# A decoder block on eight cores: score operands of three products in 48 rows, copied in 1 KB pieces, and the order of the first copies and loads

## The chip, the cores and the metric

One Trainium2 chip, eight cores. Each core runs the same program on two of the sixteen batches and holds all the weights. The metric is the device time of the slowest core in microseconds, as the median of several runs. The profile below is of one execution, on its slowest core.

## What is computed

```python
x = layernorm(x + differential_attention(x))       # 16 heads, two softmaxes of 256x256 each
x = layernorm(x + cross_attention(x, ctx))         # on channels: 16 heads of 512x512
x = layernorm(x + ffn(x))                          # ternary weights, 512 -> 2048 -> 512
# attention 1, for head h:
p1 = softmax(q1 @ k1.T * hd**-0.5); p2 = softmax(q2 @ k2.T * hd**-0.5)       # hd = 16
attn = p1 @ v - lambda_full * (p2 @ v);  attn = attn * rms(attn) * w * (1 - LAMBDA_INIT)
# attention 2:  q = Wq x + bq, k = Wk c + bk, v = Wv c + bv;  softmax(q.T k / 4) v
```

x and ctx are 16 x 256 x 512 in fp32. The FFN's weights are rounded to -1, 0 or 1 times a mean. The fp32 operands are carried as a high and a low fp16 half.

## The kernel before

**Stages and batches.** A core takes batch 0 and 1 through stage 1 (self-attention, 32 score matrices of 256 x 256 each), then both through stage 2 (cross-attention, 16 heads of 512 x 512), then the FFN. `PHASES` lists them as (0,1), (1,1), (0,2), (1,2). A phase has 8 groups, and each group's scores are computed twice.

**Names of the steps.**
- W i scales weight piece i on ScalarE (ACT, L783, to wa_h or wx_h) and makes its low half on VectorE (DVE, L1062). W_X is the four weights of stage 2 (wx), W_O the output projection of stage 1, loaded by `load_weights`.
- XT loads x transposed into `stage` (L494); XS makes its high half fx_h on ACT (L809) and XSL the low half fx_l on DVE (L1001). XC loads the context into the same `stage` (L507), CS and CSL split it (ctx_h, L809; ctx_l, L1003).
- QKP is the q and k product on TensorE (PE, L570), QK and QKL its halves (qk_h L816, qk_l L1007). VVP, VV, VVL are the same for v.
- OPS (L545) moves the halves into the score operands: 16 rows of `q_op` or `k_op` for each copy, on the DMA queue of SyncE (SP). An operand holds 4 such row blocks for q (h, l, h, l) and for k (h, l, l, h), so a product over 64 rows is the sum of all four products of halves. Rows 64 to 95 are zeros, and rows 96 and 97 hold the two halves of minus the row's maximum in q and -1 in k. An OPS step makes four copies; a half of a phase has two steps (k, then q), the whole phase 16 copies of 128 KB.
- A (L643, L648) multiplies q by k over `ROWS_A` = 96 rows, and DVE reduces its maximum (L1107, L1110). TM splits it (L1114, L1115), T transposes it on PE (L655), DVE copies it to mrow (L1124) and SP sends it into the last rows of q_op (L550).
- S (L666, L671) multiplies k by q over `ROWS_B` = 98 rows, so that the maximum is subtracted; ACT takes the exponential (L860), GpSimd (POOL) the low half of the probabilities (SUB, L925), and PE multiplies by the values (AV, L702, sixteen small products for each chunk).
- UGP and DN are the FFN's products (L744, L760). UGP begins with a product of one column (L580), and each part of DN after the first with one over 64 rows and one column (L757). WD loads pieces of the FFN's weights (L523), four at a time, for WA (absolute sums, L790) and WQ (rounding, L800, L1081).

**What sets the order.** Each engine runs its instructions in a fixed order: `timed_steps` gives each step a time from the table `TIMES`, `LAG` shifts kinds on single engines, and `ORDER` sorts by the sum. Steps of an engine are never reordered at run time; an instruction that waits on a semaphore holds all behind it. This also goes for SP, which issues every load and copy through one DMA queue. The loads of W_O and wx stand inside the step XT of batch 0, and XC follows XS by its time.

**Before the scores.** POOL fills the constant rows at the start (L913), one after another. PE's first A waits for `s_rows`, for the copies of the first half (`ops_in[0]`), and stands in PE's order behind VVP.

Of the kernel before, what the change touches and what calls it, by code (L numbers as in the profile page):

```python
# [33 lines left out]
SCALE = HD ** -0.5  # L34
W_UP = 256.0
P_SHIFT = 32.0
ROWS_A = 96
ROWS_B = 98
GROUPS = 8
GCOLS = 1024  # L40
CHUNK = 1024
# [22 lines left out]

TIMES = {
# [32 lines left out]
        "SUB": 0.28, "R1B": 0.05, "FV": 1.92, "LN1S": 0.31, "LN2S": 0.04,  # L99
    },  # L100
    "sp": {
        "T": 1.51, "WD": 1.31, "OPS": -0.84, "XC": -0.28,
    },
}

# [1 line left out]
def timed_steps():  # L107
# [9 lines left out]
        at(tm["W"] + tm["W step"] * i, ("W", i))  # L117
    at(tm["W X"], ("W", W_X))
    at(tm["W O"], ("W", W_O))
    for i in range(STAGES):  # L120
        at(tm["WD"], ("WD", i))
    for b in range(NB):
        at(tm["XT 1"] if b else -20, ("XT", b))
        at(tm[f"XS {b}"], ("XS", b), ("XSL", b), ("XC", b))
        at(tm[f"CS {b}"], ("CS", b), ("CSL", b))
        at(tm[f"LOADX {b}"], ("LOADX", b))

# [160 lines left out]
def decoder_kernel(nc, xT, x, ctx_in, wa, wx, w_ffn, sub_w, lam_in, b_qk, b_v, b_o, out):  # L288
    ctx = ExitStack()
    with ctx:  # L290
# [118 lines left out]
        xt_in = Signal(sem("xt_in"), keys("sp", "XT"), 16)  # L409
        ctx_loaded = Signal(sem("ctx_loaded"), keys("sp", "XC"), 16)  # L410
        x_in = [Signal(sem(f"x_in{b}"), [("LOADX", b)], 16) for b in range(NB)]
        ops_in = [Signal(sem(f"ops_in{i}"), [s for s in keys("sp", "OPS") if s[3] == i], 64) for i in range(2)]
        max_in = [Signal(sem(f"max_in{i}"), [s for s in keys("sp", "T") if s[3] % NG == i], 16) for i in range(NG)]
        stored = Signal(sem("stored"), keys("sp", "FN"), 16)
        a_full = Signal(sem("a_full"), RING_A)
# [39 lines left out]
        def wa_columns(i):  # L455
# [2 lines left out]
                return slice(i * 2 * D, (i + 1) * 2 * D)  # L458
            return slice((i - KB + 2) * KB * D, (i - KB + 3) * KB * D)

        def token_block(m, tb):

            return m[:, :].rearrange("p (k t) -> p k t", k=KB)[:, :, tb * P:(tb + 1) * P]
# [17 lines left out]
        def _(sp):  # L481
# [4 lines left out]
            def step(s):  # L486
                kind = s[0]
                if kind == "XT":
# [6 lines left out]
                    if b == 0:  # L495
                        for i in range(1, W_O):
                            load_weights(i)
                        sp.dma_start(sub_sb, sub_w).then_inc(s_const, 16)
                        sp.dma_start(b_qk_sb, b_qk).then_inc(s_const, 16)
                        sp.dma_start(b_o_sb, b_o).then_inc(s_const, 16)  # L500
                        sp.dma_start(bv_row[:, :], b_v.partition_broadcast(P)).then_inc(s_const, 16)
                        sp.dma_start(lam_sb[:, :], lam_in.partition_broadcast(P)).then_inc(s_const, 16)
                        load_weights(W_O)
                        sp.dma_start(wx_raw, wx).then_inc(s_w[W_X], 16)
                elif kind == "XC":
                    sp.wait_ge(x_lo.sem, x_lo.at(("XSL", s[1])))
                    sp.dma_start(stage.rearrange("p (k t) -> p k t", k=TB),  # L507
# [17 lines left out]
                elif kind == "OPS":  # L525

                    b, st, i, which = s[1:]
                    at = PHASES.index((b, st))
                    if at > 0:
                        pb, pst = PHASES[at - 1]  # L530
                        last = ("S", pb, pst, (i + 1) * CHUNKS[pst] // 2 - 1, 1)
                        sp.wait_ge(scores_full.sem, scores_full.at(last))
                    if st == 1:
                        sp.wait_ge(qk_lo.sem, qk_lo.at(("QKL", b, 2 * i + 1)))
                    elif which == 1:
                        sp.wait_ge(ctx_lo.sem, ctx_lo.at(("K2L", b, i)))
                    else:
                        sp.wait_ge(lo_done.sem, lo_done.at(("Q2L", b, i)))
                    op = k_op if which else q_op
                    for r, half in enumerate((qk_h, qk_l, qk_l, qk_h) if which else (qk_h, qk_l, qk_h, qk_l)):  # L540
                        if st == 1:
                            src = half[:, i * 1024:(i + 1) * 1024].rearrange("p (c w t) -> p c w t", c=2, w=2)[:, :, which, :]
                        else:
                            src = half[:, which * 1024 + i * 512:which * 1024 + (i + 1) * 512]
                        sp.dma_start(op[16 * r:16 * r + 16, i * 4096:(i + 1) * 4096], src).then_inc(ops_in[i].sem, 16)  # L545
                elif kind == "T":

                    g = s[3]
                    sp.wait_ge(a_free.sem, a_free.at(s))
                    sp.dma_start(q_op[96:98, g * GCOLS:(g + 1) * GCOLS], mrow[:, g % NG, :]).then_inc(max_in[g % NG].sem, 16)  # L550
                elif kind == "FN":
                    b, tb = s[1:]
                    sp.wait_ge(f_out.sem, f_out.at(s))
                    sp.dma_start(out[b, tb * P:(tb + 1) * P, :], xr[b][:, tb, :]).then_inc(stored.sem, 16)
# [7 lines left out]
        def _(pe):  # L562
# [19 lines left out]
            def step(s):  # L582
# [49 lines left out]
                elif kind == "A":  # L632
# [2 lines left out]
                    a_slot(s)  # L635
                    half = A_ITEMS[st] * GROUPS // 2
                    if b == 0 and st == 1 and i == 0:
                        pe.wait_ge(s_rows, 3 + NB)
                    if i % half == 0:
                        pe.wait_ge(ops_in[i // half].sem, ops_in[i // half].at(("OPS", b, st, i // half, 0)))  # L640
                    if st == 1:
# [129 lines left out]
        def _(act):  # L771
            def step(s):
# [37 lines left out]
                elif kind == "QK":  # L810
                    b, j = s[1:]
                    act.wait_ge(full.sem, full.at(("QKP", b, j, 1)))
                    if b > 0 and j % 2 == 0:
                        moved = ops_in[j // 2]
                        act.wait_ge(moved.sem, moved.at(("OPS", b - 1, 1, j // 2, 0)))
                    act.activation(qk_h[:, j * 512:(j + 1) * 512], bank(("QKP", b, j, 0)), ACT.Copy, scale=1 / W_UP)\  # L816
                        .then_inc(x_hi.sem, 1)
                elif kind == "VV":
                    b, tb = s[1:]
# [81 lines left out]
        def _(pool):  # L901
# [5 lines left out]
                pool.affine_select(out=m[:, :], in_=m[:, :], compare_op=ALU.not_equal, fill=1.0, base=0,  # L907
                                   pattern=[[-1, P]], channel_multiplier=1).then_inc(s_pool, 1)

            for n, (rows, value) in enumerate([(q_op[64:96, :], 0.0), (k_op[64:96, :], 0.0), (k_op[96:98, :], -1.0)]  # L910
                                              + [(v[:, :, 64:65], 1.0) for v in v1] + [(neg_half, -0.5)]):
                pool.wait_ge(*((s_rows, n) if n else (s_pool, 3)))
                pool.memset(rows, value).then_inc(s_rows, 1)  # L913
            pool.wait_ge(s_rows, 4 + NB)
            pool.wait_ge(s_const, 80)
            pool.tensor_scalar(sub_s, sub_sb, W_UP * (1.0 - LAMBDA_INIT), None, ALU.mult).then_inc(s_pool, 1)

# [33 lines left out]
        def _(dve):  # L951
# [43 lines left out]
            def low_half(kind, s):  # L995
                rest = s[1:]
                own = (kind, *rest)
                if kind in ("XS", "CS", "QK", "VV"):
# [3 lines left out]
                    elif kind == "CS":  # L1002
                        dve.tensor_tensor(ctx_l[:, :], stage, ctx_h[:, :], ALU.subtract).then_inc(x_lo.sem, 1)  # L1003
                    elif kind == "QK":
                        b, j = rest
                        cols = slice(j * 512, (j + 1) * 512)
                        dve.scalar_tensor_tensor(out=qk_l[:, cols], in0=bank(("QKP", b, j, 0)), scalar=1 / W_UP,  # L1007
                                                 in1=qk_h[:, cols], op0=ALU.mult, op1=ALU.subtract).then_inc(qk_lo.sem, 1)
                    else:
                        b, tb = rest  # L1010
                        rows = slice(tb * HEADS, (tb + 1) * HEADS)
                        dve.scalar_tensor_tensor(out=v1[b][:, rows, 0:32],
                                                 in0=bank(("VVP", b, tb, 0)).rearrange("p (h e) -> p h e", e=32),
                                                 scalar=1 / W_UP, in1=v1[b][:, rows, 32:64], op0=ALU.mult, op1=ALU.subtract)\
                            .then_inc(vv_lo.sem, 1)
# [267 lines left out]
```

## Time and profile before

| what | value |
|---|---|
| runs shown | 512.22 us median of 3 (511.94 to 512.5) |
| profiled execution | 515.8 us; span of its slowest core 514.0 |
| spans of the eight cores | 499.5 to 514.0 us |
| mean granted clock of TensorE on the slowest core | 0.810 of full speed |
| PE busy, DVE busy | 362.0 us (70%), 366.5 us (71%) |
| ACT busy, POOL busy | 225.1 us (44%), 244.3 us (48%) |
| the chain that ended last | DVE 34%, PE 33%, issue 14%, DMA 7%, POOL 5%, ACT 4% |

The span is the time from the first to the last instruction of the core. Busy time is that in which at least one instruction of an engine runs. The chain is followed back from the last instruction, at each step to what released it; "issue" in it is time for which the profile shows no cause.

### The profile page before, as it was taken

The numbers are of one execution on the slowest core, as the hardware profiler recorded it, in microseconds if no ns is written. First come the engines' busy times: TensorE is split into PE (matmuls) and PEld (weight loads), VectorE is DVE, ScalarE is ACT, GpSimd is POOL, SyncE is SP. The second block draws the span as 40 slices with busy tenths as digits, with TensorE's granted clock in tenths as the row PEclk, the third lists the DMA queues.
The fourth block names the chain that finished last, engine by engine and source line by source line (L and its number), as shares of the span: only waits on it lengthen the run. The fifth ranks groups of instructions, "written<-read, shape, count | busy, mean of one in ns | idle before, by whom it ended". The sixth has DMA issues, their size and how long they took to land.

```text
span 514.0 us, 8389 instructions; the slowest of 8 cores (499.5 to 514.0 us)
## 1 busy us (share of the span) xinstructions
PE 362.0 (70%) x3226; PEld 217.1 (42%) x3226; DVE 366.5 (71%) x625; ACT 225.1 (44%) x413; POOL 244.3 (48%) x134
## 2 busy tenths in 40 slices
PE   0943377487567666774866945667798978998995
PEld 0721146364344332242323512333366656547862
DVE  2524947656785978989799899888889864066643
ACT  3330338546464435062345645555355536503420
POOL 9800424706552356055456468665566646910000
PEclk9985559789679967565776967766789989999999
DMA  8796264943950232621211192265100000000001
GB/s 228 244 115 81 82 219 153 189 176 80 233 207 22 82 83 41 85 81 42 70 51 49 47 195 84 83 89 158 42 2 3 2 1 2 1 22 22 1 3 41
DMA packets 24520, 43.84 MB, mean 85 GB/s; under 512 B 3232, under 2 KB 15648, under 8 KB 24096
## 3 DMA queue, kind: packets, MB, share of 16 engines
q1 hardware_dynamic: 24480, 43.30, 34.9%
q8 instruction: 26, 0.43, 0.3%
q14 instruction: 14, 0.11, 0.1%
HBM read 33.72 MB, written 1.05 MB: 68 GB/s over the span
## 4 chain that ended last, share of the span: by engine, by line
DVE 34%; PE 33%; issue 14%; DMA 7%; POOL 5%; ACT 4%; SPq 1%; POOLq 0%; DVEq 0%; ACTq 0%
DVE mcol L1110 8%; PE ps_f L570 7%; PE ps_f L744 5%; DVE w L1081 5%; POOL area_prob L925 4%; DMA area_ops<-qk_l 3%; DMA area_act<-in_w_ffn 3%; PE ps_a L648 3%; PE ps_v L702 2%; PE ps_a L760 2%; PE ps_s L671 2%; PE ps_s L744 2%; PE ps_a L744 2%; DVE mcol L1107 2%; PE ps_s L570 2%
## 5 line engine op out<-in xcount | busy, mean ns | idle before, releaser
L925 POOL TENSOR_TENSOR area_prob<-area_prob 128x1024 f16<-128x1024 f32 x96 | 198.7, 2085 | 114.8 <-ACT area_prob L860 114.5
L860 ACT ACTIVATE area_prob<-ps_s 128x512 f32<-128x512 f32 x192 | 105.7, 601 | 44.4 <-PE ps_s L671 41.4
L1110 DVE TENSOR_REDUCE mcol<-ps_a 128x1 f32<-128x512 f32 x128 | 83.7, 680 | 5.0 <-PE ps_a L648 4.9
L648 PE MATMUL ps_a<-area_ops 96*128 96x512 f16 x128 | 62.3, 503 | 17.4 <-DMA area_ops<-qk_l 8.7
L702 PEld LDWEIGHTS ps_v<-values,area_prob 128*128 128x128 bf16 (+1 forms) x1536 | 60.4, 103 | 26.9 <-ACT sums L869 8.2
L702 PE MATMUL ps_v<-values,area_prob 128*128 128x33 f16 (+1 forms) x1536 | 62.5, 191 | 5.4 <-ACT sums L869 3.7
L1107 DVE TENSOR_REDUCE mcol<-ps_a 128x2 f32<-128x512 f32 x64 | 42.5, 682 | 30.7 <-PE ps_a L643 30.5
L671 PE MATMUL ps_s<-area_ops 98*128 98x512 f16 x128 | 57.5, 455 | 6.8 <-ACT area_prob L860 6.8
L643 PE MATMUL ps_a<-area_ops 96*128 96x256 f16 x128 | 30.3, 334 | 27.3 <-DMA area_ops<-qk_l 20.4
L934 POOL TENSOR_TENSOR rrms<-msq,small 128x8 f32<-128x8 f32 x8 | 13.5, 1692 | 61.1 <-DVE msq L1153 61.1
L1081 DVE SCALAR_TENSOR_TENSOR w<-area_act,small,w 128x1024 fp8e4<-128x1024 f32 x24 | 39.1, 1630 | 1.0 <-ACT w L800 1.0
L655 PE MATMUL ps_a<-ident,mhl 128*16 128x128 f16 x32 | 7.9, 248 | 40.7 <-DVE mhl L1115 40.5
L869 ACT ACTIVATE sums<-ps_v 128x260 f32<-128x260 f32 (+1 forms) x48 | 19.0, 396 | 40.0 <-PE ps_v L702 39.9
L744 PE MATMUL ps_f<-fx_l,w 128*128 128x256 f16 x144 | 34.6, 284 | 0.0
L744 PE MATMUL ps_f<-fx_h,w 128*128 128x256 f16 x144 | 34.5, 283 | 0.0
L666 PE MATMUL ps_s<-area_ops 98*128 98x256 f16 x128 | 27.2, 311 | 9.9 <-ACT area_prob L860 6.5
L790 ACT ACTIVATE area_act<-area_act 128x1024 f32<-128x1024 f32 x24 | 25.5, 1063 | 18.6 <-DMA area_act<-in_w_ffn 18.6
L800 ACT ACTIVATE w<-area_act,small 128x1024 fp8e4<-128x1024 f32 x24 | 27.7, 1153 | 0.0
L648 PEld LDWEIGHTS ps_a<-area_ops 96*128 96x128 f16 x128 | 13.6, 107 | 33.4 <-DVE mcol L1110 19.2
L643 PEld LDWEIGHTS ps_a<-area_ops 96*128 96x128 f16 x128 | 11.7, 111 | 35.8 <-issue 21.1
L655 PEld LDWEIGHTS ps_a<-ident,mhl 128*16 128x16 f16 x32 | 2.8, 86 | 55.3 <-issue 35.5
L938 POOL TENSOR_TENSOR rstd<-var,small 128x1 f32<-128x1 f32 x8 | 7.4, 922 | 38.4 <-DVE var L970 38.4
(197 smaller groups left out, 732.7 us busy)
## 6 DMA issues: line engine op xcount, KB each, us to landing
area_act<-in_w_ffn SPq DMA_DIRECT2D x48, 512.0 KB, 4.0
area_ops<-qk_h SPq DMA_DIRECT2D x32, 128.0 KB, 5.2
area_ops<-qk_l SPq DMA_DIRECT2D x32, 128.0 KB, 5.7
area_prob<-in_wa SPq DMA_DIRECT2D x4, 512.0 KB, 9.0
hid<-in_xT SPq DMA_DIRECT2D x2, 512.0 KB, 4.8
area_prob<-in_wa SPq DMA_DIRECT2D x1, 1024.0 KB, 14.0
area_act<-in_wa SPq DMA_DIRECT2D x1, 1024.0 KB, 18.4
area_act<-in_wx SPq DMA_DIRECT2D x1, 1024.0 KB, 25.1
```

The lines of the kernel that those rows point to most:

```text
L570: last = pe.matmul(dst, a, c, start=k == 0 and j == 0, stop=k == n - 1 and j == 2)
L643: last = pe.matmul(bank_a(s)[:, tb * T:(tb + 1) * T], q_op[0:ROWS_A, i * T + tb * P:i * T + tb * P + P], k_op[0:ROWS_A, i * T:(i + 1) * T] ...
L648: last = pe.matmul(bank_a(s), q_op[0:ROWS_A, i * P:(i + 1) * P], k_op[0:ROWS_A, h * D:(h + 1) * D], start=True, stop=True)
L671: last = pe.matmul(bank(s), k_op[0:ROWS_B, h * D + kb * P:h * D + kb * P + P], q_op[0:ROWS_B, h * D:(h + 1) * D], start=True, stop=True)
L702: last = pe.matmul(ps_v[:, r * width:(r + 1) * width], part[:, col:col + P], rhs, start=start, stop=True, skip_group_check=True)
L744: last = pe.matmul(bank(s)[:, w * T:(w + 1) * T], w8[:, w, k * E + e * P:k * E + e * P + P], half[:, k * T:(k + 1) * T], start=k == 0 and ...
L800: act.activation(w8[:, w, piece * WCOLS:(piece + 1) * WCOLS], w_stage[n % STAGES], ACT.Sign, bias=half_sc[:, w:w + 1], saturate=False).the ...
L860: act.activation(prob32[t % N32][:, half * BANK:(half + 1) * BANK], bank(s), ACT.Exp, scale=SCALE)\
L925: pool.tensor_tensor(prob_lo[t % NPL], prob32[t % N32], prob_hi[t % N32], ALU.subtract)\
L1081: dve.scalar_tensor_tensor(out=dst, in0=w_stage[i % STAGES], scalar=half_sc[:, w:w + 1], in1=dst, op0=ALU.is_gt, op1=ALU.min, saturate=Fal ...
L1107: dve.tensor_reduce(mcol[:, g % NG, 2 * n:2 * n + 2], bank_a(s).rearrange("p (t k) -> p t k", t=TB), AX.X, ALU.max).then_inc(a_free.sem, 1)
L1110: dve.tensor_reduce(mcol[:, g % NG, n:n + 1], bank_a(s), AX.X, ALU.max).then_inc(a_free.sem, 1)
```

## The change

- The score operands have three row blocks in place of four: q (h, l, h), k (h, h, l). The product of the two low halves is left out. The maximum's rows are 48 and 49, `ROWS_A` is 48, `ROWS_B` 50. An OPS step makes three copies in place of four.
- In stage 1, `heads_pair` makes ACT and DVE write the halves of q and k so that what goes into one partition's run is 512 neighbouring fp16 numbers (1 KB) in place of two runs of 256. In stage 2 the runs were 1 KB already.
- POOL fills one area, `k_op[32:50]` with -1, in place of three. SP waits for it before the first copy into k_op.
- A step LWO of its own loads W_O, by its time behind the six copies of the first half; the load of wx comes before them. XC of batch 0 has a time of its own and stands behind the next three copies.
- XS of batch 0 comes before the first weight piece on ACT.

```diff
-ROWS_A = 96
-ROWS_B = 98
+ROWS_A = 48
+ROWS_B = 50
...
-    ..., "XS 0": -12.54,
+    ..., "XS 0": -14.1, "XC 0": -8.2, "XC 1": 0.86, "LWO": -8.3,
...
-        "T": 1.51, "WD": 1.31, "OPS": -0.84, "XC": -0.28,
+        "T": 1.51, "WD": 1.31, "OPS": -0.84, "XC": 0,
...
+    at(tm["LWO"], ("LWO",))
...
-        at(tm[f"XS {b}"], ("XS", b), ("XSL", b), ("XC", b))
+        at(tm[f"XS {b}"], ("XS", b), ("XSL", b))
+        at(tm[f"XC {b}"], ("XC", b))
...
+        def heads_pair(m, j):
+
+            return m[:, j // 2 * 1024:(j // 2 + 1) * 1024].rearrange("p (w c t) -> p c w t", w=2, c=2)[:, j % 2, :, :]
...
-                        load_weights(W_O)
                         sp.dma_start(wx_raw, wx).then_inc(s_w[W_X], 16)
+                elif kind == "LWO":
+                    load_weights(W_O)
...
-                    op = k_op if which else q_op
-                    for r, half in enumerate((qk_h, qk_l, qk_l, qk_h) if which else (qk_h, qk_l, qk_h, qk_l)):
...
+                        src = half[:, i * 1024 + which * 512:i * 1024 + (which + 1) * 512] if st == 1 else \
+                            half[:, which * 1024 + i * 512:which * 1024 + (i + 1) * 512]
                         sp.dma_start(op[16 * r:16 * r + 16, i * 4096:(i + 1) * 4096], src).then_inc(ops_in[i].sem, 16)
+
+                    if which and at == 0 and i == 0:
+                        sp.wait_ge(s_rows, 1)
+                    for r, half in enumerate((qk_h, qk_h, qk_l) if which else (qk_h, qk_l, qk_h)):
+                        place(k_op if which else q_op, r, half)
...
-            for n, (rows, value) in enumerate([(q_op[64:96, :], 0.0), (k_op[64:96, :], 0.0), (k_op[96:98, :], -1.0)]
+            for n, (rows, value) in enumerate([(k_op[32:50, :], -1.0)]
```

SP's queue at the start of the program, before. `wa` in area_act is W_O, `wx` the weights of stage 2, `ctx_in` the context, the rows with qk the copies (OPS), the row with mrow the first transfer of maxima (T):

```order
L484 DMA area_act<-in_wa 128x2048
L504 DMA area_act<-in_wx 128x2048
L507 DMA hid<-in_ctx_in 128x2x512
L545 DMA area_ops<-qk_h 16x16x256
L545 DMA area_ops<-qk_l 16x16x256 x2
L545 DMA area_ops<-qk_h 16x16x256 x2
L545 DMA area_ops<-qk_l 16x16x256
```

and of the change, up to the first transfer of maxima:

```order
L509 DMA area_act<-in_wx 128x2048
L549 DMA area_ops<-qk_h 16x8x512 x2
L549 DMA area_ops<-qk_l 16x8x512
L549 DMA area_ops<-qk_h 16x8x512
L549 DMA area_ops<-qk_l 16x8x512
L549 DMA area_ops<-qk_h 16x8x512
L490 DMA area_act<-in_wa 128x2048
L549 DMA area_ops<-qk_h 16x8x512 x2
L549 DMA area_ops<-qk_l 16x8x512
L514 DMA hid<-in_ctx_in 128x2x512
```

The six copies of the first half now stand between the load of wx and that of W_O, and the context's load behind nine copies; three more copies and the first mrow follow it.

ACT's order at the start, before (wa_h is a weight piece's high half, fx_h that of x):

```order
L783 ACT_TABLE_LOAD
L783 ACTIVATE wa_h<-area_prob 128x1024 x2
L809 ACTIVATE fx_h<-hid 128x1024
L783 ACTIVATE wa_h<-area_prob 128x1024
L816 ACTIVATE qk_h<-ps_s 128x512
```

and of the change:

```order
L818 ACT_TABLE_LOAD
L818 ACTIVATE fx_h<-hid 128x1024
L792 ACTIVATE wa_h<-area_prob 128x1024 x3
L825 ACTIVATE qk_h<-ps_s 128x2x256
```

x's high half has moved from behind two weight pieces to the front. On DVE its low half now stands behind one weight piece in place of two.

PE's order is the same before and after, apart from the rows of the operands. A piece of it in stage 2, of the change (ps_a is A, ps_s is S, ps_v is AV):

```order
L711 MATMUL ps_v<-values,area_prob 128x33 x16
L680 MATMUL ps_s<-area_ops 128x512
L657 MATMUL ps_a<-area_ops 128x512
L680 MATMUL ps_s<-area_ops 128x512
L657 MATMUL ps_a<-area_ops 128x512
L711 MATMUL ps_v<-values,area_prob 128x33 x16
```

The products of the operands' rows stand in short runs between the sixteen products over 128 rows. Nothing moved here; over the whole program such a run ends in other work 127 times and begins behind it 124 times.

## Rows read from the trace of the kernel before

**Rows 1.** Chain of waits in the head: start us, us, what

```profile
30.33 14.47 DMA area_ops<-qk_l
...
44.93 0.60 PE ps_a L643 x2
...
48.45 1.13 DVE ctx_l L1003
49.58 0.12 DVE mrow L1124
```

**Rows 2.** SP's timeline: start us, us, engine, line, op, out<-in

```profile
7.82 0.61 SPq L504 DMA_DIRECT2D area_act<-in_wx  x1
13.71 0.39 SPq L507 DMA_DIRECT2D hid<-in_ctx_in  x1
22.76 0.72 SPq L545 DMA_DIRECT2D area_ops<-qk_h  x1
```

**Rows 3.** DMA issues of wx, the context and xT: KB, us to landing

```profile
area_act<-in_wx SPq DMA_DIRECT2D x1, 1024.0 KB, 25.1
...
hid<-in_ctx_in SPq DMA_DIRECT2D x1, 512.0 KB, 22.3
...
hid<-in_xT SPq DMA_DIRECT2D x1, 512.0 KB, 6.5
```

**Rows 4.** Windows: stretch, us, busy of each engine, PEclk, DMA share, GB/s

```profile
20.00:22.00 2.00, 2.00 (x21) 1.79 (x19) 1.33 (x2) 0.92 (x3) 2.00 (x1) 1.00 0.96 285
26.00:36.00 10.00, 5.79 (x30) 2.65 (x27) 2.81 (x5) 1.82 (x3) 0.00 (x0) 0.97 0.95 111
...
126.00:134.00 8.00, 4.51 (x64) 3.04 (x62) 7.12 (x18) 5.54 (x12) 2.07 (x2) 0.81 1.22 119
209.00:216.00 7.00, 4.12 (x9) 0.80 (x9) 6.89 (x15) 0.00 (x0) 0.00 (x0) 0.50 1.10 131
```

**Rows 5.** Timelines of ACT, DVE and POOL in the head

```profile
5.98 1.06 ACT L783 ACTIVATE wa_h<-area_prob 128x1024 f16<-128x1024 f32 x1 [3.96 <-DMA area_prob<-in_wa]
...
11.19 1.04 ACT L809 ACTIVATE fx_h<-hid 128x1024 f16<-128x1024 f32 x1
...
31.83 0.61 ACT L821 ACTIVATE values<-ps_s 128x512 f16<-128x512 f32 x1 [1.98 <-PE ps_s L570]
...
12.46 1.22 DVE L1001 TENSOR_TENSOR fx_l<-hid,fx_h 128x1024 f16<-128x1024 f32 x1
...
2.07 20.87 POOL L913 MEMSET area_ops<- 32x8192 f16 x3
```

**Rows 6.** Timelines of PE and ACT where they stop for the DMA

```profile
103.05 0.59 PE L643 MATMUL ps_a<-area_ops 96*128 96x256 f16 x2 [7.23 <-DMA area_ops<-qk_l]
...
137.56 1.06 ACT L790 ACTIVATE area_act<-area_act 128x1024 f32<-128x1024 f32 x1 [6.03 <-DMA area_act<-in_w_ffn]
```

**Rows 7.** PE's timeline around a product of 64 rows

```profile
498.55 0.38 PE L760 MATMUL ps_a<-w,wa_l 128*128 128x512 fp8e4 x1
498.86 0.17 PE L757 MATMUL ps_a<-ident 64*128 64x1 f16 x1
498.97 0.39 PE L760 MATMUL ps_a<-w,wa_h 128*128 128x512 fp8e4 x1
```

**Rows 8.** PE's timeline between two UGP, where 96, 98 and 128 rows alternate

```profile
387.37 0.38 PE L648 MATMUL ps_a<-area_ops 96*128 96x512 f16 x1
387.59 0.56 PE L702 MATMUL ps_v<-values,area_prob 128*128 128x33 f16 x16
387.99 0.38 PE L671 MATMUL ps_s<-area_ops 98*128 98x512 f16 x1
...
388.79 0.18 PE L580 MATMUL ps_f<-ident 128*128 128x1 f16 x1 [0.20 <-DVE hid L1208]
```

**Rows 9.** Chain of waits from 366 to 447 us, first and last such step

```profile
372.49 0.45 PE ps_v L702 x16
...
446.64 0.43 PE ps_s L671 x2
```

More of the change, by code:

```diff
@@ L411, in decoder_kernel @@
         x_in = [Signal(sem(f"x_in{b}"), [("LOADX", b)], 16) for b in range(NB)]
-        ops_in = [Signal(sem(f"ops_in{i}"), [s for s in keys("sp", "OPS") if s[3] == i], 64) for i in range(2)]
+        ops_in = [Signal(sem(f"ops_in{i}"), [s for s in keys("sp", "OPS") if s[3] == i], 48) for i in range(2)]
         max_in = [Signal(sem(f"max_in{i}"), [s for s in keys("sp", "T") if s[3] % NG == i], 16) for i in range(NG)]
@@ L538, in step, with place @@
                         sp.wait_ge(lo_done.sem, lo_done.at(("Q2L", b, i)))
-                    op = k_op if which else q_op
-                    for r, half in enumerate((qk_h, qk_l, qk_l, qk_h) if which else (qk_h, qk_l, qk_h, qk_l)):
[L541 to L544, printed above, removed]
+                    def place(op, r, half):
+                        src = half[:, i * 1024 + which * 512:i * 1024 + (which + 1) * 512] if st == 1 else \
+                            half[:, which * 1024 + i * 512:which * 1024 + (i + 1) * 512]
                         sp.dma_start(op[16 * r:16 * r + 16, i * 4096:(i + 1) * 4096], src).then_inc(ops_in[i].sem, 16)
+                    if which and at == 0 and i == 0:
+                        sp.wait_ge(s_rows, 1)
+                    for r, half in enumerate((qk_h, qk_h, qk_l) if which else (qk_h, qk_l, qk_h)):
+                        place(k_op if which else q_op, r, half)
                 elif kind == "T":
@@ L549, in step @@
                     sp.wait_ge(a_free.sem, a_free.at(s))
-                    sp.dma_start(q_op[96:98, g * GCOLS:(g + 1) * GCOLS], mrow[:, g % NG, :]).then_inc(max_in[g % NG].sem, 16)
+                    sp.dma_start(q_op[48:50, g * GCOLS:(g + 1) * GCOLS], mrow[:, g % NG, :]).then_inc(max_in[g % NG].sem, 16)
                 elif kind == "FN":
@@ L637, in step @@
                     if b == 0 and st == 1 and i == 0:
-                        pe.wait_ge(s_rows, 3 + NB)
+                        pe.wait_ge(s_rows, 1 + NB)
                     if i % half == 0:
@@ L815, in step @@
                         act.wait_ge(moved.sem, moved.at(("OPS", b - 1, 1, j // 2, 0)))
-                    act.activation(qk_h[:, j * 512:(j + 1) * 512], bank(("QKP", b, j, 0)), ACT.Copy, scale=1 / W_UP)\
+                    act.activation(heads_pair(qk_h, j), bank(("QKP", b, j, 0)).rearrange("p (w t) -> p w t", w=2), ACT.Copy,
+                                   scale=1 / W_UP)\
                         .then_inc(x_hi.sem, 1)
@@ L913, in _ @@
                 pool.memset(rows, value).then_inc(s_rows, 1)
-            pool.wait_ge(s_rows, 4 + NB)
+            pool.wait_ge(s_rows, 2 + NB)
             pool.wait_ge(s_const, 80)
@@ L1005, in low_half @@
                         b, j = rest
-                        cols = slice(j * 512, (j + 1) * 512)
-                        dve.scalar_tensor_tensor(out=qk_l[:, cols], in0=bank(("QKP", b, j, 0)), scalar=1 / W_UP,
-                                                 in1=qk_h[:, cols], op0=ALU.mult, op1=ALU.subtract).then_inc(qk_lo.sem, 1)
+                        dve.scalar_tensor_tensor(out=heads_pair(qk_l, j),
+                                                 in0=bank(("QKP", b, j, 0)).rearrange("p (w t) -> p w t", w=2), scalar=1 / W_UP,
+                                                 in1=heads_pair(qk_h, j), op0=ALU.mult, op1=ALU.subtract).then_inc(qk_lo.sem, 1)
                     else:
```

2 rows, old and new, of the table TIMES are left out of this document.

## The prediction

> **What bounds the kernel now.** I read the chain of waits first, then SP's own timeline, then the landing times, then the list of waits by engine. In the head of the program the chain holds its longest single piece: 14.47 us in which TensorE has nothing to do and the copies that build the score operands are under way. The first score product starts at 44.93 us, ctx_l is made at 48.45, the first row of maxima is copied for its transfer at 49.58 [rows 1]. SP issued the loads of wx and of the context at 7.82 and 13.71, before the first copy at 22.76 [rows 2], and they landed 25.1 and 22.3 us after their issue, at 32.9 and 36.0 [rows 3]. So the copies stand in one queue behind loads that no engine needs yet. The DMA engines are near full all the while: 285 GB/s with loads alone, 111 with loads and 512-byte pieces mixed, 119 with 512-byte pieces, 131 with 1 KB pieces [rows 4]. Further on no single engine bounds: every engine works in a fixed order, the chain passes between DVE and PE, and two more stops come from the copies: PE waits 7.23 us until 103.05 for operands, and ACT 6.03 until 137.56 for a weight piece that was issued behind eight copies [rows 6].
>
> **The change part by part.** Durations are of the profiled execution, 515.8 us long (span 514.0); the median of the runs shown is 512.2, so I subtract from both.
>
> *x scaled first.* xT lands at 1.19 + 6.5 = 7.7 us [rows 3]; ACT scaled it only at 11.19, behind the second weight piece, and DVE ended its low half at 12.46 + 1.22 = 13.7 [rows 5]. Now: ACT 7.7 to 8.8 for x, to 9.8 for the first weights (landed by 5.98), DVE 1.23 for their low half and 1.22 for that of x, which is 12.3. PE starts 1.4 us earlier, and the q and k halves too: the first copy goes out at 21.4 in place of 22.76. The first half of the weights is now 4 us later than it was, which costs nothing, since x's low half still comes after it.
>
> *Fewer and longer copies, ahead of the two loads.* Eight copies of 128 KB for a half become six. By rows 4 a copy takes 131 KB / 119 = 1.10 us in 512-byte pieces and 1.00 in 1 KB pieces; all sixteen copies of the head had 512-byte pieces, the twelve now have 1 KB. The first six need six issues of about 0.65 us and 6.0 us of the DMA engines, so they land near 29.5. PE ends the v product that stands before the scores at 31.8 [rows 5], now 30.4. The first score product moves from 44.9 to about 30.5, by 14.4 us.
>
> That is not the gain, because of **what is late next**. DVE's order is: four maxima, their split, the context's low half, and only then the copy of the maxima that SP must send before any S product. The context is now loaded behind six copies, W_O and three more copies. Its landing by the sum of prices: six copies 6.0, W_O 1.05 MB at 285 GB/s 3.7, three copies 3.0, the context 0.52 MB 1.8, together 14.5 from 21.4, plus one or two for what is left of wx, 37 to 38. By the mixed rate of 111 GB/s for the same 2.75 MB it is 25 us, so 46. I take 39, near the first, since the 1 KB pieces and the smaller number of copies speak for it. Then ACT 1.05, DVE 1.2, and the maxima are copied at 41.4 in place of 49.58. **Start: -8.1 us**, with ends of -14.4 (the context lands by 33) and about -1 (lands at 46). W_O lands behind the first copies, near 31 to 35; its low half is worked on by DVE only after the second x, near 50, so it costs nothing in any of these cases.
>
> *The later copies.* At 95.9 PE stops for the first half of batch 1: eight copies with a weight piece between them. Two fewer and 1 KB pieces take 8 x 1.10 - 6 x 1.00 = 2.8 us off the queue. The stop of 7.23 shrinks by 2.8. The weight piece behind the eight copies at 124 to 130 lands 2.8 earlier, and ACT with it. **Together -5.6**, ends 0 and -8. In the second stage the pieces were 1 KB already and only two copies of eight go (2.0 us each time); DVE's own work covers its wait there, so I give nothing, and at most 2 if that cover is thin.
>
> *The pad of rows.* 96 and 98 rows become 48 and 50. Rows as such cost no time: a product of 96 rows and 512 columns is followed by the next 0.22 us later, 387.37 to 387.59 [rows 8], as one of 128 rows. POOL fills one area in place of three, 6.9 us in place of 20.9 [rows 5], hidden either way, since its next work waits for the first exponential.
>
> But a product of 64 rows or fewer among products of 128 isn't free. The trace has one such kind, L757 (64 rows, one column): it starts 0.31 after its predecessor of 512 columns, where 0.22 is usual, and the next one starts another 0.11 after it, though one column takes next to nothing [rows 7]. So going in costs 0.09 and coming out about as much, while going from 96 rows to 128 costs nothing: 387.37 to 387.59, and the sixteen AV products to the S behind them, 0.40 for 16 x 0.025 [rows 8]. With 48 and 50 rows every change between score products and other work becomes such a pair; in PE's order there are 127 into other work and 124 back. 251 x 0.09 = 22.6 us is the upper end, nothing the lower, if 48 rows behave as 96. Most of it falls in time in which PE waits anyway: between two pairs of the up and gate product PE does S, A, AV, S, A and then has nothing to do from 387.99 + 2 x 0.22 = 388.43 to 388.79: 0.36 us, just the price of four changes [rows 8]. What counts are the stretches in which the chain itself runs over PE's scores and AV products. From 372 to the end of the scores near 447 it has about 30 changes, in four such stretches [rows 9]; I take as many again in the 300 us before, where DVE holds more of the chain. By that rule the 5.4 stands and by the reading that rows don't matter it is 0.
>
> The Trainium skill also has 512 bytes as enough for full rate ("DMA: Bandwidth & Descriptors", Specifications). By it the longer pieces would give nothing, each later place 2.2 in place of 2.8, and the forecast would be 1.2 us higher; rows 4 show 10%.
>
> **Sum**: -8.1 - 5.6 + 5.4 = -8.3. 515.8 becomes 507.5 and the median 512.2 becomes **503.9 us**.
>
> **Rivals.** (1) *The 64-row changes sit on the path*: one mechanism, PE's drains at the 251 changes. It ends slower than before once over 152 of them count (13.7 / 0.09); with all, 512.2 - 13.7 + 22.6 = 521. For it: PE works 70% of the span. Against: the idle 0.36 above, and DVE, which works 71%. Chance 0.08. (2) *48 rows cost nothing*, or all of it is hidden: 512.2 - 13.7 = 498.5. Against it stands L757. Chance 0.20. (3) *The context takes the place of the copies*: it lands at 44 or later, the start gives 0 to 3 us, and the time is 512.2 - 2 - 5.6 + 5.4 = 510. For it: the mixed rate of rows 4. Chance 0.15. (4) *Fewer rows lower TensorE's granted clock*, so that it stays at the lower of its two levels where it now rises. Against: the rows of before give the same clock to 96-row and 128-row work of like density; even ten more stretches of 3 us at half speed would cost 15 us, giving 519. Chance 0.03. (5) *The order doesn't change as told*: the issue order of SP has the six copies ahead of W_O, so this has no chance. The forecast has 0.54, with 498 to 509 as its own range.
>
> **Range**: 494 (rival 2 with an early context) to 514 (rival 3 with more drains than I count). A measurement of this kernel tells 0.2%, about 1 us. Faster 0.84 (forecast, rival 2, most of rival 3), same 0.06, slower 0.10 (rivals 1 and 4).
>
> **What would show it.** Right: the first A product near 30.5 us; ctx_h on ACT near 39 and the first copy of maxima near 41; the wait at batch 1's first half near 4.5 us; products with 48 rows beginning 0.09 later than their predecessor's columns ask for when that had 128 rows. Wrong: ctx_h at 44 or later (rival 3), S to AV steps with no gap (rival 2), PE's busy share up and DVE's waits for PE longer between 200 and 440 (rival 1), a granted clock well under 0.81 (rival 4).

## The result and the profile after

The changed kernel is **slower by 1.0%**: 518.06 us, the median of 18 runs, against 513.03 for the kernel before on the same chips. The ratio is 1.0096, with a 95% interval of 1.0068 to 1.0125; this and every ratio below leave out the executions in which one die ran visibly slower at a lower clock. The forecast was 503.9, and its range ended at 514.

The first lines of the profile page after, of the execution with a span of 519.4 us:

```profile
PE 407.3 (78%) x3226; PEld 220.2 (42%) x3226; DVE 365.2 (70%) x625; ACT 227.3 (44%) x413; POOL 230.3 (44%) x132
PE 44%; DVE 33%; issue 9%; ACT 4%; DMA 4%; POOL 3%; SPq 1%; POOLq 0%; DVEq 0%; ACTq 0%
```

The number of products is the same, but PE is busy for 407.3 us where it was busy for 362.0, and it holds 44% of the chain of waits (second line). The cores and their granted clock, before (first two lines) and after:

```profile
die 0 (median of its cores): 506.0 us, clock 0.813
die 1 (median of its cores): 508.1 us, clock 0.813
```
```profile
die 0 (median of its cores): 510.5 us, clock 0.760
die 1 (median of its cores): 510.6 us, clock 0.761
```

A clock of 0.813 is a mean of two levels, 2.4 GHz (1.0) and 1.2 GHz (0.5). After the change every core spends more time at the lower one. So two things are to be told apart: products that each take longer at a given level, and more time at the lower level.

**The head did what it was to do, in part.** Chain of waits after, in the same stretch as [rows 1]:

```profile
31.51 9.60 DMA hid<-in_ctx_in
...
41.14 1.06 ACT ctx_h L818
...
42.23 1.22 DVE ctx_l L1013
43.45 0.12 DVE mrow L1134
```

The 14.47 us of copies are gone from the chain. In their place stands the load of the context, as foreseen, and the maxima are copied at 43.45 in place of 49.58. PE's timeline there, with PE's stop for the first half of batch 1, which answers to the first of [rows 6]:

```profile
31.48 0.81 PE L652 MATMUL ps_a<-area_ops 48*128 48x256 f16 x6 [0.45 <-DMA area_ops<-qk_h]
...
43.63 1.20 PE L652 MATMUL ps_a<-area_ops 48*128 48x256 f16 x4 [7.06 <-DVE mrow L1134]
...
95.57 0.38 PE L652 MATMUL ps_a<-area_ops 48*128 48x256 f16 x2 [2.48 <-DMA area_ops<-qk_h]
```

The first score product starts at 31.48 (44.93 before), but the products behind it then wait 7.06 us for mrow, that is, for the context. The stop at batch 1 has shrunk from 7.23 to 2.48, and the stop of ACT for a weight piece from 6.03 to the 2.83 of this row of its timeline:

```profile
127.02 1.06 ACT L799 ACTIVATE area_act<-area_act 128x1024 f32<-128x1024 f32 x1 [2.83 <-DMA area_act<-in_w_ffn]
```

**The rows of the operands.** PE's timeline after in stage 2, first in a stretch at full clock, then in one at half clock:

```profile
404.20 0.38 PE L657 MATMUL ps_a<-area_ops 48*128 48x512 f16 x1
404.51 0.57 PE L711 MATMUL ps_v<-values,area_prob 128*128 128x33 f16 x16
405.01 0.39 PE L680 MATMUL ps_s<-area_ops 50*128 50x512 f16 x1
405.24 0.38 PE L657 MATMUL ps_a<-area_ops 48*128 48x512 f16 x1
405.55 0.18 PE L589 MATMUL ps_f<-ident 128*128 128x1 f16 x1
```
```profile
368.25 0.19 PE L589 MATMUL ps_f<-ident 128*128 128x1 f16 x1
...
372.55 0.60 PE L657 MATMUL ps_a<-area_ops 48*128 48x512 f16 x1
373.08 0.64 PE L711 MATMUL ps_v<-values,area_prob 128*128 128x33 f16 x16
373.65 0.60 PE L680 MATMUL ps_s<-area_ops 50*128 50x512 f16 x1
374.05 0.63 PE L657 MATMUL ps_a<-area_ops 48*128 48x512 f16 x1
374.62 0.19 PE L589 MATMUL ps_f<-ident 128*128 128x1 f16 x1
```

The clock of these two stretches (columns as in [rows 4]):

```profile
368.30:374.60 6.30, 6.30 (x39) 3.16 (x38) 4.93 (x9) 2.48 (x4) 3.77 (x2) 0.50 0.01 3
404.00:405.50 1.50, 1.50 (x21) 0.66 (x20) 0.88 (x3) 1.42 (x4) 0.36 (x1) 1.00 0.00 0
```

Read starts, not durations. At full clock A to AV is 0.31 (404.20 to 404.51) where [rows 8] show 0.22, and AV to S 0.50 where they show 0.40. Each change costs 0.09 to 0.10, as L757 foretold. At half clock A to AV is 0.53, where 512 columns take 0.43 (run 6 below shows such a step): a change costs about 0.10 there. Over all eight cores the medians of such steps with 48 rows lie 0.08 to 0.10 above those of the kernel before at full clock, and 0.10 to 0.14 above them at half clock. The steps to and from T, which the count of 127 and 124 in "The change" leaves out, hardly grew (S to T 0.31 before and 0.32 after, T to A 0.15 in both).

### The profile page after: what moved, and what is told of

Its sections match the earlier page's. It is cut to its first block, busy times and chain, and to the rows that moved or that the text cites. A ratio compares the mean times of both kernels' runs of the same rounds, so it can differ in the third digit from the quotient of the medians.

```text
span 519.4 us, 8372 instructions; the slowest of 8 cores (506.9 to 519.4 us)
## 1 busy us (share of the span) xinstructions
PE 407.3 (78%) x3226; PEld 220.2 (42%) x3226; DVE 365.2 (70%) x625; ACT 227.3 (44%) x413; POOL 230.3 (44%) x132
## 4 chain that ended last, share of the span: by engine, by line
PE 44%; DVE 33%; issue 9%; ACT 4%; DMA 4%; POOL 3%; SPq 1%; POOLq 0%; DVEq 0%; ACTq 0%
PE ps_f L579 8%; PE ps_f L753 7%; DVE mcol L1120 6%; PE ps_v L711 5%; PE ps_s L680 4%; PE ps_a L657 4%; DVE w L1091 4%; PE ps_a L769 2%; PE ps_a L753 2%; PE ps_s L753 2%; DVE mcol L1117 2%; DVE mhl L1125 2%; PE ps_s L579 2%; DVE mhl L1124 2%; DMA hid<-in_ctx_in 2%
## 5 line engine op out<-in xcount | busy, mean ns | idle before, releaser
L657 PE MATMUL ps_a<-area_ops 48*128 48x512 f16 x128 | 67.0, 539 | 11.8 <-DVE mcol L1120 7.7
L711 PEld LDWEIGHTS ps_v<-values,area_prob 128*128 128x128 bf16 (+1 forms) x1536 | 55.9, 105 | 40.1 <-issue 26.1
L680 PE MATMUL ps_s<-area_ops 50*128 50x512 f16 x128 | 63.6, 504 | 5.6 <-ACT area_prob L870 5.6
L652 PE MATMUL ps_a<-area_ops 48*128 48x256 f16 x128 | 30.9, 336 | 17.6 <-DVE mcol L1117 7.6
L753 PE MATMUL ps_f<-fx_l,w 128*128 128x256 f16 x144 | 41.3, 319 | 0.0
L753 PE MATMUL ps_f<-fx_h,w 128*128 128x256 f16 x144 | 41.2, 318 | 0.0
L675 PE MATMUL ps_s<-area_ops 50*128 50x256 f16 x128 | 29.6, 337 | 5.3 <-ACT area_prob L870 5.1
L657 PEld LDWEIGHTS ps_a<-area_ops 48*128 48x128 f16 x128 | 13.7, 108 | 31.2 <-DVE mcol L1120 17.2
L896 ACT ACTIVATE tanh_b<-ps_f,small 128x256 f32<-128x256 f32 x18 | 8.5, 474 | 38.9 <-PE ps_f L753 38.9
L1216 DVE SCALAR_TENSOR_TENSOR hid<-tanh_b,ps_f 128x256 f32<-128x256 f32 x18 | 7.5, 419 | 24.7 <-ACT tanh_b L896 24.6
```

Of the source, the lines that this page charges most:

```text
L652: last = pe.matmul(bank_a(s)[:, tb * T:(tb + 1) * T], q_op[0:ROWS_A, i * T + tb * P:i * T + tb * P + P], k_op[0:ROWS_A, i * T:(i + 1) * T] ...
L657: last = pe.matmul(bank_a(s), q_op[0:ROWS_A, i * P:(i + 1) * P], k_op[0:ROWS_A, h * D:(h + 1) * D], start=True, stop=True)
L675: last = pe.matmul(bank(s)[:, kb * T:(kb + 1) * T], k_op[0:ROWS_B, m * T + kb * P:m * T + kb * P + P], q_op[0:ROWS_B, m * T:(m + 1) * T], ...
L680: last = pe.matmul(bank(s), k_op[0:ROWS_B, h * D + kb * P:h * D + kb * P + P], q_op[0:ROWS_B, h * D:(h + 1) * D], start=True, stop=True)
L711: last = pe.matmul(ps_v[:, r * width:(r + 1) * width], part[:, col:col + P], rhs, start=start, stop=True, skip_group_check=True)
L753: last = pe.matmul(bank(s)[:, w * T:(w + 1) * T], w8[:, w, k * E + e * P:k * E + e * P + P], half[:, k * T:(k + 1) * T], start=k == 0 and ...
```

## The experiments

"Ratio" is to the kernel before, timed on the same chip: runs 1 to 4 on one chip, runs 5 to 12 on a second. The ratios have intervals of 0.003 to 0.006 to each side, so a difference of two of them is uncertain by about 0.005. First three that take the change apart.

**1. The order alone**, on the kernel before:

```
+ "XS 0": -14.1, "XC 0": -8.2, "XC 1": 0.86, "LWO": -8.3,
+ elif kind == "LWO": load_weights(W_O)
```

> Before with the order alone: x scaled first, wx loaded before the copies, W_O behind the eight copies of the first half, the context behind twelve. Rows, row blocks and 512-byte pieces are those of before. Theory (the new order gains at the start, the rows lose later): first S product 2 to 5 us earlier, granted clock as before (0.81), time 0.985 to 0.995 of before. Rival (the order gains nothing because the context is late): ratio 0.998 to 1.005.

Measured: ratio 0.9993 [0.9958, 1.0028], clock medians as before. Nothing was gained, so the expectation missed. Its chain:

```profile
31.95 11.82 DMA hid<-in_ctx_in
43.80 1.06 ACT ctx_h L812
44.89 1.23 DVE ctx_l L1006
46.11 0.12 DVE mrow L1127
```

The context lands at 43.77 on this core, behind twelve copies of 512-byte pieces and W_O, where before it landed at 36.0. The first score product comes 7.4 us earlier than before on the median core, the first S no earlier (49.1 against 48.9): the context's later place in the queue takes back what the earlier copies win.

**2. The rows alone**: three blocks and 48/50 rows, the order and the pieces of before.

```
- ROWS_A = 96, ROWS_B = 98; four copies an operand
+ ROWS_A = 48, ROWS_B = 50; three copies an operand
```

> Before with the rows alone: three row blocks, 48 and 50 rows, three copies in place of four; order and 512-byte pieces of before. Theory (every change between products of up to 64 rows and of 128 rows costs TensorE time): 251 changes more, PE busy up by some 40 us, mean granted clock 0.76, time 1.01 to 1.025 of before. Rival (the order of the loads is what costs): 0.99 to 1.00, clock 0.81.

Measured: 1.0200 [1.0149, 1.0252], clock 0.733 to 0.763 by core, PE busy 402.3. The rows alone make it slower by 2%, although two copies of eight go with them. PE's busy time is up by 40.3, as expected.

**3. The changed kernel, its rows filled up to 96 and 98** with zeros (and -1 in the rows of the maxima). Order, copies and pieces are those of the change:

```
- ROWS_A = 48; ROWS_B = 50
+ ROWS_A = 96; ROWS_B = 98
- (k_op[32:50, :], -1.0)
+ (area_ops[32:64, :], 0.0), (area_ops[64:96, :], 0.0), (k_op[96:98, :], -1.0)
```

> The changed kernel with the pad of rows put back: three row blocks in rows 0 to 47, zeros in 48 to 95, the maximum in rows 96 and 97, products over 96 and 98 rows. Copies, 1 KB pieces and order are those of the change. Theory (changes of the row mode): clock back to 0.81, PE busy near 362 us, time 0.975 to 0.99 of before, so 1.5 to 3% under the changed kernel. Rival (something else of the change costs, such as the late context or the copies): 1.00 to 1.01 of before.

Measured: 0.9818 [0.9779, 0.9857]. With the added rows, which compute nothing, the change is a gain of 1.8%; without them it is a loss of 1.0%. The rows cost 0.0278 of 512.2, 14.2 us, the largest effect of this study.

```profile
PE 360.6 (72%) x3226; PEld 217.7 (43%) x3226; DVE 365.2 (73%) x625; ACT 225.3 (45%) x413; POOL 244.6 (49%) x134
DVE 36%; PE 33%; issue 14%; POOL 6%; DMA 5%; ACT 4%; SPq 2%; POOLq 0%; DVEq 0%; ACTq 0%
```

PE is busy 46.7 us less than with 48 rows, and DVE holds the larger part of the chain again.

**4 and 5. Where is the step?** The kernel before with A alone over 64, or 66, of its 96 rows (rows from 64 on are zeros in A):

```
- ROWS_A = 96
+ ROWS_A = 64        (in run 5: 66)
```

> Before with one constant: the A products over 64 rows in place of 96 (the rows left out are zeros, so every sum is the same); S stays at 98 rows. 297 changes between 64-row and wider products more than before, with everything else as before. Theory (changes of the row mode): clock 0.74 to 0.77, time 1.015 to 1.035 of before, each change 0.09 us or more. Rival (the change lost by its copies or order): 0.998 to 1.002.

> Before with the A products over 66 rows in place of 96 (the rows left out are zeros). A third fewer rows at work in A, as in the run with 64, but none of the changes between 64-row and wider products. Theory (it is the change of row mode, not the number of rows): granted clock 0.80 to 0.82, time 0.997 to 1.003 of before. Rival (fewer rows at work lower the granted clock by themselves): clock 0.77 to 0.79, 1.01 or more.

Measured: 64 rows 1.0170 [1.0112, 1.0228], PE busy 399.0; 66 rows 1.0035 [0.9993, 1.0077], PE busy 371.3. Two rows make 1.3% of difference. So there is a step between 64 and 66 rows, and the 48-row form is not special. The clock of run 4 (first two lines) and run 5:

```profile
die 0 (median of its cores): 513.9 us, clock 0.772
die 1 (median of its cores): 514.7 us, clock 0.778
```
```profile
die 0 (median of its cores): 509.9 us, clock 0.789
die 1 (median of its cores): 508.2 us, clock 0.786
```

The expectation for 66 rows missed in its clock: 0.79 is below the 0.813 of before, with no row-mode change added. What that clock costs here is not resolved, since the interval of 1.0035 includes 1. And run 4 lies below run 5 again, with two rows of zeros fewer in A: the changes bring a lower clock with them, besides the 0.09 to 0.14 that each takes.

**6. The changed kernel over 66 and 68 rows**, to weigh the step against the clock:

```
+ ROWS_A = 66; ROWS_B = 68
+ (area_ops[32:64, :], 0.0), (q_op[64:68, :], 0.0), (k_op[64:68, :], -1.0)
+ sp.dma_start(q_op[66:68, ...], mrow[...])
```

> The changed kernel with A over 66 rows and S over 68, the rest of the 66 filled with zeros; order and copies as changed. It has the 64 changes per core of the kernel before, since no product but T's is below 65 rows. Theory 1 (the changes of row mode cost the time, at full and half clock alike): close to the kernel with 96 and 98 rows, ratio to before 0.980 to 0.992, TensorE busy near 365 us, granted clock 0.79 to 0.82. Theory 2 (fewer rows lower the granted clock, and that is the cost): most of the way to the changed kernel, ratio 1.000 to 1.010, clock near 0.77, busy near 380 us or more. Both in parts: between, with the clock near 0.79.

Measured: 0.9912 [0.9879, 0.9945]: between the two theories. Cores, and PE's timeline at half clock and at full clock:

```profile
die 0 (median of its cores): 504.6 us, clock 0.769
die 1 (median of its cores): 503.9 us, clock 0.774
```
```profile
366.91 0.63 PE L657 MATMUL ps_a<-area_ops 66*128 66x512 f16 x1
367.34 0.21 PE L589 MATMUL ps_f<-ident 128*128 128x1 f16 x1
...
406.77 0.38 PE L657 MATMUL ps_a<-area_ops 66*128 66x512 f16 x1
406.99 0.56 PE L711 MATMUL ps_v<-values,area_prob 128*128 128x33 f16 x16
407.40 0.38 PE L680 MATMUL ps_s<-area_ops 68*128 68x512 f16 x1
407.61 0.38 PE L657 MATMUL ps_a<-area_ops 66*128 66x512 f16 x1
408.20 0.18 PE L589 MATMUL ps_f<-ident 128*128 128x1 f16 x1 [0.20 <-DVE hid L1218]
```

The steps are 0.43 at half clock and 0.22 and 0.41 at full clock: no change costs anything. All the same the clock is 0.77, nearer to the 0.76 of 48 rows than to the 0.816 of 96. So the cost has two parts: **96 to 66 rows lowers the granted clock and costs 0.0094 (4.8 us, uncertain by 2.6); 66 to 48 rows brings the changes and costs 0.0184 (9.4 us, uncertain by 2.2).** The second part is not the changes' own time alone: the clock falls further in it, from 0.77 to 0.76, by the changes as in runs 4 and 5, and possibly by the 18 rows fewer, which no run separates.

**7. More rows.** Run 9 below, with S over all 128 rows, the added ones zeros in q and -1 in k:

```
- ROWS_B = 98
+ ROWS_B = 128
+ (area_ops[64:128, :], 0.0), (k_op[96:128, :], -1.0)
```

> The fastest kernel so far (96 and 98 rows, the context's load behind six copies), with S over all 128 rows, rows 98 to 127 filled with zeros and -1. Nothing is computed by the added rows. Theory 1 (more rows raise the granted clock, as 96 to 66 lowered it from 0.81 to 0.77): clock 0.83 to 0.85 where 98 rows gave 0.814 to 0.832, ratio to before 0.962 to 0.970. Theory 2 (the effect of rows ends below 96, or it comes by A alone): clock 0.815 to 0.832, ratio 0.968 to 0.976 as at 98 rows.

Measured: 0.9709 [0.9660, 0.9757]. The clock rose, as theory 1 had it. The time is just outside theory 1's range and inside theory 2's, and within the intervals of run 9's 0.9723.

```profile
die 0 (median of its cores): 491.0 us, clock 0.842
die 1 (median of its cores): 490.5 us, clock 0.838
```

PE is busy 357.0 us there against 358.9. From 0.82 to 0.84 of clock, no gain in time is shown.

**8. The pieces**: run 3 with 512-byte pieces in the first stage.

```
- heads_pair(qk_h, j) ... src = half[:, i * 1024 + which * 512: ...]
+ qk_h[:, j * 512:(j + 1) * 512] ... src = ...rearrange("p (c w t) -> p c w t", c=2, w=2)[:, :, which, :]
```

> The padded version of the changed kernel (0.982 of before) with stage 1's pieces back at 512 bytes. Theory (fewer copies bring most, longer pieces 0.1 us a copy): 0.983 to 0.989. Rival (512 bytes are enough for full rate): 0.982, the first maxima copied at the same time. Second rival (longer pieces bring most): 0.990 or more.

Measured: 0.9897 [0.9849, 0.9946]. By the ratios the 1 KB pieces are worth 0.0079, 4 us of the 9.3 that run 3 gains, but this is uncertain by 0.0062, or 3.2 us. Between the two traces the end of the median core differs by 1.9 us. Fewer copies and the order together bring the rest, and the order alone brought nothing (run 1).

**9 to 11. What is late next in the head.** Run 9 is run 3 with the context's load behind six copies and W_O behind twelve. In run 10 the context is behind all twelve copies, and its low half follows the second copy of maxima on DVE, with W_O behind the first transfer of maxima. Run 11 is run 9 with DVE's low half late.

```
  run 9:  + "XC 0": -8.3, "LWO": -7.5
  run 10: + "XC 0": -7.5, "LWO": -1.5, "CS 0": -0.2
  run 11: + "XC 0": -8.3, "LWO": -7.5, "CS 0": -0.2
```

> The padded version of the changed kernel with the context's load ahead of the second half's copies and W_O behind them, so the context has six copies before it and not nine copies and W_O. Theory (the context's landing at 41 us is what the first transfer of maxima waits for): ctx_h 5 us earlier, first S product 2 to 4 us earlier, time 0.974 to 0.979 of before. Rival (what the chain names is only one of several that come at the same time): no change against 0.982.

> The padded version with the context's low half on VectorE behind the second copy of maxima in place of ahead of the first, the context's load behind all twelve copies, W_O behind the first transfer of maxima. Theory: the first copy of maxima follows the first four reductions, near 35 us, the first S product near 38 to 40 in place of 44.8, and the time is 0.965 to 0.975 of before. Rival (the context or W_O is late at its next reader and takes it back): 0.978 to 0.985.

> As the run with 96 and 98 rows and the context's load behind six copies, and DVE's context residual behind the second maxima copy as well. Theory 1 (what holds the first score product is the context's residual ahead of the maxima copies on DVE): first S 1 to 2 us earlier than 41.1, ratio to before 0.968 to 0.972. Rival (the start is given back before phase (1,1), since the vector product waits for the context's residual then): ratio 0.972 to 0.976, phase (1,1) no earlier than 85.8.

Measured, in this order: 0.9723 [0.9684, 0.9761], 0.9762 [0.9726, 0.9798] and 0.9735 [0.9699, 0.9771]. Run 9's context has landed by 33.9, on ACT's timeline, and is off the chain:

```profile
33.94 1.06 ACT L818 ACTIVATE ctx_h<-hid 128x1024 f16<-128x1024 f32 x1 [1.93 <-DMA hid<-in_ctx_in]
```

Its maxima are copied at 36.67. Going further gives nothing: in run 10 S starts earliest, at 40.1 on the median core, and then the second batch's x is late, in its chain:

```profile
40.84 0.21 DVE mrow L1134
41.05 1.14 DVE ctx_l L1013
42.22 4.02 DMA hid<-in_xT
```

Run 10 lies between its two expectations, and run 11 missed the gain expected of it and fell to its rival. Run 9 beats the kernel before by 2.8% and the changed one by 3.7% (0.9723 / 1.0096).

**12. The same order with 48 and 50 rows**:

```
+ "XC 0": -8.3, "LWO": -7.5
```

> The changed kernel, 48 and 50 rows, with the context's load behind six copies and the output projection's behind twelve. Theory (the order's gain and the rows' cost are independent and add up): the order was worth 0.0095 of the ratio on 96 rows, so 1.0096 less that, 0.997 to 1.004; granted clock near 0.76. Rival (the rows' cost takes the earlier start up, since the earlier start only adds waiting behind DVE): 1.005 to 1.012.

Measured: 0.9998 [0.9971, 1.0026]. Against run 9 the rows cost 0.0275 here, as the 0.0278 against run 3: the two effects add.

## Where the time went, by phase

Starts in us, each the median over the eight cores of one traced execution, worked out from the start times of the products. (b, s) is a batch and a stage.

```
                  first A  first S  A of (1,1)  A of (0,2)  A of (1,2)  last S   end
before              40.9     48.9      97.5        194.7       298.4     439.8   507.1
order alone         33.5     49.1      98.0        194.0       298.9     440.7   508.0
after (48/50)       31.0     44.8      92.5        187.1       294.7     443.2   510.5
66/68 rows          30.7     45.6      93.2        187.9       293.6     436.8   504.0
96/98 rows (run 3)  30.3     44.8      92.3        185.1       288.8     431.2   498.5
run 9               31.0     41.1      85.8        178.9       282.6     424.6   491.9
```

Up to 92 the three forms of rows are within 1 us of each other. From 92 to the last S, 96 rows take 338.9, 66 rows 343.6 and 48 rows 350.7. The steps are 4.7 and 7.1 us; the ratios, which go by the slowest core of many executions, have 4.8 and 9.4. They lie in different places: the first 4.7 mostly before 294 (200.4 against 196.5), the 7.1 mostly behind it, where 48 rows take 148.5 and 66 rows 143.2. The windows of the slowest core show the clock of the two stretches, for 96, 66 and 48 rows:

```profile
95.00:290.00 195.00, 137.24 (x1152) 74.42 (x1152) 163.29 (x288) 91.86 (x176) 96.09 (x55) 0.75 0.34 89
290.00:440.00 150.00, 115.46 (x1259) 70.44 (x1260) 117.13 (x178) 77.03 (x141) 97.95 (x48) 0.85 0.18 49
```
```profile
95.00:290.00 195.00, 147.12 (x1133) 79.03 (x1134) 159.66 (x282) 88.92 (x170) 93.46 (x53) 0.69 0.31 85
290.00:440.00 150.00, 119.23 (x1195) 69.94 (x1195) 117.89 (x177) 80.06 (x143) 96.25 (x47) 0.75 0.21 53
```
```profile
95.00:290.00 195.00, 153.56 (x1151) 74.36 (x1151) 160.53 (x283) 90.51 (x173) 95.37 (x54) 0.70 0.31 87
290.00:440.00 150.00, 125.77 (x1046) 63.94 (x1045) 114.94 (x174) 72.90 (x128) 84.06 (x42) 0.67 0.20 52
```

These are three single cores. Over all eight, the mean clock of the second stretch is 0.86, 0.76 and 0.73, and that of the first 0.75, 0.70 and 0.69. A lower clock does not cost everywhere: behind 290, 66 rows run at 0.76 where 96 have 0.86, and lose 0.8 us.

A period from one up and gate product to the next, with S, A, AV, S, A between, takes 3.43 us at full clock before and with 66 rows, and 3.45 after (medians of 93 to 107 periods wholly at full clock). So the slack of 0.36 that the prediction read in [rows 8] does absorb the four changes there, and 48 rows cost next to nothing as long as the clock is up. At half clock nothing is idle: the period from 368.25 to 374.62 above takes 6.37 with PE busy for 6.30 of 6.30 us. Eight such periods lie wholly at half clock after, over the eight cores, and none in the kernels with 66 or 96 rows or before. Runs 4 and 5 say in part what lowers the clock there: with A over 66 rows it is 0.785 from 290 to 440, with 64 rows 0.758 (means of eight cores), so the changes go with a lower clock. How the clock comes to follow rows and changes stays open.

## Why the prediction was wrong

The sum was -8.1 - 5.6 + 5.4 = -8.3. The runs, as ratios of 512.2 us, give -9.3 for all that is not rows (run 3), +9.4 for 66 rows to 48, which brings the changes of row mode, and +4.8 for 96 rows to 66, which lowers the clock, together +4.9. That is 1.0096. Three steps failed, each by 4 to 5 us: the clock, put at nothing, cost 4.8; the changes, put at 5.4, cost 9.4; the gain, put at 13.7, was 9.3. No one of them alone turns the forecast into a loss.

- **x scaled first, earlier first A**: right. x's high half starts at 8.0 (7.7 forecast) and the first score product at 31.0 on the median core, 31.48 on the slowest (30.5 forecast).
- **Start, -8.1: a term mis-sized, by about 4.** The context landed at 41.1, not at 39, and the maxima were copied at 43.45, not at 41.4. The profiled core 2 had also begun its scores 4.0 us behind the median core (44.9 against 40.9), so a sum made from it overstates. On the median core the first S moved by 4.1 us. The rival that the context takes the copies' place (0.15) asked for a landing at 44 and is met about halfway. Run 9 shows that the load's place decides it: six copies ahead, and not nine and W_O, bring it in by 33.9, and with it a further gain of 0.0095 (0.9818 to 0.9723, uncertain by 0.0055).
- **Later copies, -5.6: right in sum, not place by place.** From the first S to the first A of (0,2), run 3 gains another 5.5 (9.6 less 4.1); one of these is lost again by the end. The forecast had 2.8 at each of two places. On the slowest core the stop at batch 1 came out at 2.48 where 4.4 was expected, but up to the first A of (1,1) the median core gained only 1.1, and 4.4 behind it.
- **Row-mode changes, +5.4: a term mis-sized.** The price, 0.09 at full clock, was right; the Trainium skill's rule ("TensorEngine Tiling (Array Packing)", Key Properties), that a change of mode drains the engine, agrees with every run: 64 rows pay and 66 do not. The count was wrong. 60 of 251 changes on the path were taken, 30 read from 372 to 447 us and as many again for the 300 us before. The measured 9.4 is that of 67 to 104 changes, at 0.14 or 0.09 each, if all of it were their own time. By the starts of S on the median core, 48 rows lose 0.7 us against 66 up to 185. They lose 2.3 from there to 331, 2.8 to 379, and 1.4 behind that, where nearly all the 30 had been read, at 2.7. So the count fell short where it had been carried over and not read. From 185 to 331 the mean clock is 0.60 and from 331 to 379 it is 0.63; behind 379 it is 0.96. At the lower level a change costs up to 0.14, and in the periods seen wholly at that level no idle time covers it.
- **Rows as such cost nothing: the term put at nothing that cost 4.8.** That rows leave the start of the next product alone was right; that they leave the clock alone, wrong. The prediction gave it 0.03, as rival 4. "The rows of before give the same clock to 96-row and 128-row work" compared two kinds of work of one kernel; it was no evidence on what 66 rows do. Between 96 and 66 rows no product's step takes longer at its level, and still the clock falls from 0.816 to 0.77.
- **Rival 1** was priced to need 152 changes on the path by itself. It did not need them: with a smaller gain (9.3 in place of 13.7), 9.4 for the changes only used it up, and 4.8 of clock made a loss of it. The chance of 0.10 for slower weighed each rival alone. Two of its signs of being wrong came true: PE's busy share up (rival 1), and a clock well under 0.81 (rival 4).
- **Longer pieces**: the forecast had 0.6 us for them at each place (2.8 less 2.2). Run 8 gives them 4 us with an uncertainty of 3.2, and its trace 1.9, of which 1.1 are there at the first S. The Trainium skill's "DMA: Bandwidth & Descriptors" (Specifications), with 512 bytes enough for full rate, does not agree for these copies with the 119 and 131 GB/s of [rows 4], and run 8 points the same way.

## What to carry to other kernels

In this kernel fewer contraction rows saved a product no time, and cost it twice: at 64 rows or fewer nearly every change to other work took about 0.1 us more, and with fewer rows the clock stayed at its lower level longer. When operands shrink, fill them up with zero rows and time both forms. A slack read at full clock was not there at half clock, so a count of what is "on the path" needs one reading at each level. A term read from the slowest core needs the other cores beside it: here that core was 4.0 us late at its first score product. And when several adverse effects each fall short of a loss, add them before giving the loss a chance.

## What the runs showed of the hardware

- The granted clock goes with the rows of a part of the products: median 0.842 and 0.838 (die 0 and die 1) with 98 rows of S made 128, 0.825 and 0.820 for the same kernel at 96/98, 0.818 and 0.814 in run 3, 0.769 and 0.774 at 66/68, 0.760 and 0.761 at 48/50. The added rows were zeros against zeros or -1. Why it does is not shown.
- A change between 128-row products and products of up to 64 rows costs 0.09 us at 2.4 GHz and 0.10 to 0.14 at 1.2 GHz, each way. 66 and 68 rows behave as 128. The changes come with a lower clock too: 0.772 and 0.778 with A over 64 rows, 0.789 and 0.786 over 66.
- Copies of 16 rows from one part of SBUF to another gained from 1 KB pieces over 512-byte ones: 131 against 119 GB/s in [rows 4], and 0.8% of this kernel's time, uncertain by 0.6%.
